# Final residual of a one-core block: added in memory by GpSimd's transfers in place of VectorE, with matmuls on constants ahead of the final sums

## Chip, core and metric

One core of a Trainium2 chip runs the whole block. The metric is the device time of one execution in microseconds: the median of the runs is 418.97 us.

## What is computed

4096 tokens of 128 numbers pass a state-space mixer and then a mixture of eight experts, of which each token uses two. Both are wrapped in a layer norm before, a layer norm after and a residual:

```
x = x + _layernorm(_L0_attn_ref(_layernorm(x), ...))          # called x2 below
x = x + _layernorm(_L0_ffn_ref(_layernorm(x), ...))           # the output

# _L0_ffn_ref: top 2 of 8 experts, softmax over the two
hidden = silu(x_flat @ wge.T) * (x_flat @ wue.T)
acc   += we[:, None] * (hidden @ wde.T)
# _layernorm: (x - mean) / sqrt(var + 1e-5), over the 128 numbers of a token
```

Everything is float32. The change touches only the last line's `x + _layernorm(...)` and the way its result reaches memory.

## The kernel before

Tokens go through in eight groups (`NT` = 8) of 512 (`TT` = 4 rows for each of the 128 partitions). `xt` in SBUF holds all groups; the mixer's residual (`c_x2`) turns it into x2 in place. Each token is then written twice, with its weight and its place, into lists in memory, one list for each expert, and the experts work through 71 tiles (`TILES`) of 128 rows of these lists. The first 48 slots (`MIDDLE`) of this stage also hold what is left of the mixer for the last groups, the rest runs as a loop. Per tile:

- SyncE (SP) loads the rows: `load_rows`, L342 to L344. It runs up to three tiles ahead of the transposes (L1395). It also writes padding rows at the eight list ends (L371, L372), with the loads of tiles 42 to 44 between them and those of 45 to 47 after.
- TensorE (PE): transpose L1395, gate and up L1404, transposes L1411, down L1421.
- ScalarE (ACT) weighs the result (L622), and GpSimd (POOL) scatters it into `results` (L444, L445) with an indirect transfer of 128 rows of 512 bytes.

The end of the program begins when all scatters have landed:

- SP loads the two results of each token, group by group, into `pair` (which lies in the buffer `w_hi`): eight loads of 512 KB, L390.
- PE adds the two for groups 1 to 7 by two float32 matmuls with the identity each, L1500, and signals `f_sum`. Each matmul of 128x512 is two instructions in the trace, one for each pass. Group 0 is added by VectorE (DVE), L1275.
- DVE takes the moments (`final_stats`: L1248, L1255) and, for two groups at a time, the root (`final_root`: L784, L722 to L743, L788, L789), with the next two groups' statistics between the root's steps; it signals `f_rs`.
- ACT normalises groups 0 to 6, one group in four instructions, L686, into two buffers by turns, `o_n` and `h_n`, and signals `f_on`. A buffer is free once DVE has added it to `xt` (`final_add`, L1271, `f_out`). Group 7 is normalised by DVE, L1289.
- SP writes each finished group of `xt` to `out`, 256 KB as 512 rows of 512 bytes, L394.

The order on each engine is that of the code; engines wait for each other by semaphores alone.

Of the kernel before, what the change touches and what calls it, by code (L numbers as in the profile page):

```python
# [27 lines left out]
ALU = mybir.AluOpType  # L28
ACT = mybir.ActivationFunctionType
AX_X = mybir.AxisListType.X  # L30

P = 128
# [3 lines left out]
TILE = 512  # L36
TT = TILE // P
J = TT * TOPK
NT = N // TILE
# [7 lines left out]
TABLES = (0, 16, 24, 32, 40, 48)  # L47
# [59 lines left out]
def step(n, unroll):  # L107
    return Step(n, n % unroll, n // unroll, unroll)
# [7 lines left out]
def wait(eng, sem, value):  # L116

    if not isinstance(value, int) or value > 0:
        eng.wait_ge(sem, value)
# [38 lines left out]
def block_kernel(nc, x, consts, vecs, proj_w, phi_b, router_w, experts, out):  # L158
    ctx = ExitStack()
    with ctx:  # L160
# [3 lines left out]
        def sem(name):  # L164
            return ctx.enter_context(nc.semaphore(name))
# [86 lines left out]
        silu, hidden = x_c, front  # L252
        h_T = sb("h_T", [P, 2, I])
        pair = w_hi[:].bitcast(F32).rearrange("p (n t k d) -> p n t k d", n=NT, k=TOPK, d=D)
        normed = [o_n[:], h_n[:, 0]]
        final_moments = [tuple(sb(f"{n}_f{q}", [P, 2 * TT] + tail) for n, tail in (("moments", [2]), ("rs", []), ("nm", [])))
                         for q in range(2)]

# [24 lines left out]
        def bank_free(eng, sem, t, alone):  # L283
# [11 lines left out]
            c_sq c_inv c_hn c_prod c_o c_rs2 c_on c_x2 c_x2_stat c_rs3 c_rows rows_free c_rT_mm c_rT c_logits_mm c_margin c_onehot c_count  # L295
            c_slot c_tanh c_weight tables
            m_xT m_xhi m_meta m_xlo m_gate_mm m_up_mm m_silu m_h m_hT m_h_out m_y_mm m_y m_dest
            scatter_carried carried fixed f_first f_sum f_stat f_moments f_rs f_on f_on_last f_out stored""".split()
        S = namedtuple("Semaphores", names)(*(sem(n) for n in names))

        scattered = [sem(f"scattered{k}") for k in range(2)]
# [1 line left out]
        m_loaded = [sem(f"m_loaded{k}") for k in range(4)]  # L303
        m_sent = [sem(f"m_sent{k}") for k in range(SENDS)]
        f_loaded = [sem(f"f_loaded{k}") for k in range(NT)]

        def total(t):

            return ps_total[t] if t else first_total
# [8 lines left out]
        @block.sync  # L318
        def _(sp):
            xg = x.rearrange("(g p) d -> p g d", p=P)  # L320
            sp.dma_start(vec[:], vecs).then_inc(S.vec_in, 16)
            sp.dma_start(con[:, 0:L], consts[:, 0:L]).then_inc(S.time_in, 16)
            sp.dma_start(xt[:, 0:TT, :], xg[:, 0:TT, :]).then_inc(S.x0, 16)
            sp.dma_start(xt[:, TT:2 * TT, :], xg[:, TT:2 * TT, :]).then_inc(S.x1, 16)
            sp.dma_start(con[:, L:], consts[:, L:]).then_inc(S.con_in, 16)
            sp.dma_start(pw[:], proj_w).then_inc(S.consts_in, 16)
            sp.dma_start(pb, phi_b).then_inc(S.consts_in, 16)
            sp.dma_start(rw[:], router_w).then_inc(S.consts_in, 16)
            sp.dma_start(xt[:, 2 * TT:, :], xg[:, 2 * TT:, :]).then_inc(S.xrest, 16)

            def weights_in(t):
                wait(sp, S.split_lo, t.n - 1)
                sp.dma_start(raw[:, t.mod * GU:(t.mod + 1) * GU], experts[:, bass.ds(t.n * RAW, GU)]).then_inc(raw_in[t.mod], 16)
                sp.dma_start(w_down[:, bass.ds(t.n, 1)].rearrange("p e c d -> p (e c d)"),
                             experts[:, bass.ds(t.n * RAW + GU, I)]).then_inc(S.down_in, 16)

            in_line(NT, 2, lambda at: weights_in(at(0)))


            def load_rows(t):  # L340
                wait(sp, S.m_xT, t.n - 3)
                at = sp.value_load(tile_row[0:1, bass.ds(t.n, 1)], min_val=0, max_val=LISTS - P)  # L342
                wait(sp, m_sent[t.mod % SENDS], (ring(t, SENDS)[1] - 1) * 16)
                sp.dma_start(x_in[:, t.mod, :], lists[bass.ds(at, P), :]).then_inc(m_loaded[t.mod % 4], 16)  # L344


            def list_landed(listed):

                done = (listed + 1) // 2 if listed % 2 else listed // 2
                sp.wait_ge(scattered[(listed - 1) % 2], 16 * J * done)  # L350

            list_landed(LISTED - 1)
            list_landed(LISTED)
            sp.wait_ge(S.tables, 1)
            for t in range(8):
                load_rows(step(t, UNROLL))
            sp.wait_ge(S.pads, 1)
            sp.dma_start(lists[SPARE_AT:LISTS, :].rearrange("(k p) c -> p k c", p=P),
                         pad_rows[:, E:E + SPARE, :]).then_inc(S.padded, 16)
            for t in range(8, TABLES[1]):  # L360
                load_rows(step(t, UNROLL))

            for k in range(1, 5):
                list_landed(LISTED + k)
                sp.wait_ge(S.tables, k + 1)
                for t in range(TABLES[k], min(TABLES[k + 1], MIDDLE - 6)):
                    load_rows(step(t, UNROLL))

            sp.wait_ge(S.ends, 1)
            for e in range(E):  # L370
                end = sp.value_load(list_end[0:1, e:e + 1], min_val=0, max_val=SPARE_AT - P)  # L371
                sp.dma_start(lists[bass.ds(end, P), :], pad_rows[:, e, :]).then_inc(S.padded, 16)  # L372
                if e % 2 and e < E - 1:
                    load_rows(step(MIDDLE - 6 + e // 2, UNROLL))
            for t in range(MIDDLE - 3, MIDDLE):
                load_rows(step(t, UNROLL))

            sp.wait_ge(S.tables, 6)
            sp.wait_ge(S.padded, 16 * (E + 1))
            for k in range(2):  # L380
                sp.wait_ge(scattered[k], 16 * J * NT // 2)

            pipeline(sp, TILES, 4, UNROLL, lambda at: load_rows(at(0)) if at(0) else None, done=MIDDLE)


            for k in range(SENDS):
                sp.wait_ge(m_sent[k], 16 * ((TILES - 1 - k) // SENDS + 1))
            pairs = results[0:PAD_DEST, :].rearrange("(g p k) d -> p g k d", p=P, k=TOPK)
            for t in range(NT):
                sp.dma_start(pair[:, t], pairs[:, t * TT:(t + 1) * TT, :, :]).then_inc(f_loaded[t], 16)  # L390
            groups = out.rearrange("(g p) d -> p g d", p=P)
            for t in range(NT):
                sp.wait_ge(S.f_out, t + 1)
                sp.dma_start(groups[:, t * TT:(t + 1) * TT, :], xt[:, t * TT:(t + 1) * TT, :]).then_inc(S.stored, 16)  # L394
            sp.wait_ge(S.stored, 16 * NT)

        @block.gpsimd
        def _(pool):
# [76 lines left out]

            between(drain, expert_slot)
            pipeline(pool, TILES, 4, UNROLL, expert_slot, done=MIDDLE)


        @block.scalar  # L480
        def _(act):
# [198 lines left out]
            for t in range(NT - 1):  # L680
                _, rs, nm = final_moments[t // 2 % 2]
                act.wait_ge(S.f_rs, t // 2 + 1)
                wait(act, S.f_out, t - 1)
                for k in range(TT):
                    col = t % 2 * TT + k
                    last = nc.scalar.activation(normed[t % 2][:, k, :], total(t)[:, k, :], ACT.Identity,  # L686
                                                bias=nm[:, col:col + 1], scale=rs[:, col:col + 1])
                last.then_inc(S.f_on, 1)

        @block.vector  # L690
        def _(dve):
# [573 lines left out]
                wait(dve, S.f_on, 2 * (q - 1))  # L1265
                scale_shift(moments, n, rs[:], nm[:], S.f_rs)

            def final_add(t):
                dve.wait_ge(S.f_on, t + 1)
                at = xt[:, t * TT:(t + 1) * TT, :]  # L1270
                vec_.tensor_tensor(at, at, normed[t % 2], ALU.add).then_inc(S.f_out, 1)  # L1271

            dve.wait_ge(S.c_on, NT)
            dve.wait_ge(f_loaded[0], 16)
            vec_.tensor_tensor(first_total, pair[:, 0, :, 0, :], pair[:, 0, :, 1, :], ALU.add).then_inc(S.f_first, 1)  # L1275
# [1 line left out]
            final_stats(0, no_gap)  # L1277
            for q in range(NT // 2):
                final_root(q, (lambda gap, q=q: final_stats(q + 1, gap)) if q + 1 < NT // 2 else nothing)
                if q:  # L1280
                    final_add(2 * q - 2)
                    final_add(2 * q - 1)
            t = NT - 1
            _, rs, nm = final_moments[t // 2 % 2]
            dve.wait_ge(S.f_rs, NT // 2)
            dve.wait_ge(S.f_out, NT - 2)
            for k in range(TT):
                col = t % 2 * TT + k
                last = vec_.tensor_scalar(normed[t % 2][:, k, :], ps_total[t][:, k, :], rs[:, col:col + 1], nm[:, col:col + 1],  # L1289
                                          ALU.mult, ALU.add)  # L1290
            last.then_inc(S.f_on_last, 1)
            final_add(t - 1)
            dve.wait_ge(S.f_on_last, 1)
            at = xt[:, t * TT:(t + 1) * TT, :]
            vec_.tensor_tensor(at, at, normed[t % 2], ALU.add).then_inc(S.f_out, 1)

        @block.tensor
        def _(pe):
            def x_T(t):
# [194 lines left out]
            pipeline(pe, TILES, 4, UNROLL, expert_slot, done=MIDDLE)  # L1494

            pe.wait_ge(S.m_y, TILES)
            for t in range(1, NT):
                pe.wait_ge(f_loaded[t], 16)
                for k in range(TOPK):
                    last = pe.matmul(ps_total[t], ident, pair[:, t, :, k, :], start=(k == 0), stop=(k == TOPK - 1))  # L1500
                last.then_inc(S.f_sum, 1)
# [33 lines left out]
```

## Time and profile before

| what | value |
|---|---|
| runs | 417.96, 418.97, 419.5 us |
| profiled execution, its own time | 419.92 us |
| its span (first to last instruction) | 418.1 us |
| busy share PE, DVE, ACT, POOL | 78%, 70%, 58%, 43% |
| mean granted clock of TensorE | 0.92 |
| last result of the experts on ACT | 381.69 to 382.06 us |
| first load of `pair` issued | 384.89 us |
| first matmul of the sums | 390.38 us |
| first and last store issued | 404.4 and 415.1 us |

The span starts with the first instruction of the profiled execution and ends with its last; the 1.8 us between span and own time lie around it. The granted clock is given as a share of 2.4 GHz, so that 0.50 is the level of 1.2 GHz and 1.00 that of 2.4 GHz. An engine that is idle costs something only if the end waits for it: of interest here are the 36 us after the last expert result, where no other work is left to hide anything.

### The profile page before, as it was taken

The numbers are of one execution on the slowest core, as the hardware profiler recorded it, in microseconds if no ns is written. First come the engines' busy times: TensorE is split into PE (matmuls) and PEld (weight loads), VectorE is DVE, ScalarE is ACT, GpSimd is POOL, SyncE is SP. The second block draws the span as 40 slices with busy tenths as digits, with TensorE's granted clock in tenths as the row PEclk, the third lists the DMA queues.
The fourth block names the chain that finished last, engine by engine and source line by source line (L and its number), as shares of the span: only waits on it lengthen the run. The fifth ranks groups of instructions, "written<-read, shape, count | busy, mean of one in ns | idle before, by whom it ended". The sixth has DMA issues, their size and how long they took to land.

```text
span 418.1 us, 8053 instructions
## 1 busy us (share of the span) xinstructions
PE 328.1 (78%) x1977; PEld 269.2 (64%) x1977; DVE 293.7 (70%) x1128; ACT 243.5 (58%) x666; POOL 178.1 (43%) x245
## 2 busy tenths in 40 slices
PE   0658086939494878999999999999999999994670
PEld 0236082818282666978798879788888888883230
DVE  5899999999999987678694876857333333330396
ACT  3753337575757466585865686756666666662054
POOL 0000000056575636834685477578764434434000
PEclk9999576887888699999999999999999999999595
DMA  7622020113130013111211122223421111101935
GB/s 220 220 75 76 0 78 6 69 19 110 20 109 19 32 38 97 50 44 44 62 52 51 41 66 64 53 59 90 110 78 51 40 53 52 38 28 32 353 94 151
DMA packets 30108, 30.77 MB, mean 74 GB/s; under 512 B 4352, under 2 KB 24832, under 8 KB 30064
## 3 DMA queue, kind: packets, MB, share of 16 engines
q1 hardware_dynamic: 25744, 21.33, 18.1%
q0 software_dynamic: 4320, 8.92, 6.5%
q8 instruction: 19, 0.31, 0.3%
q14 instruction: 25, 0.20, 0.2%
HBM read 18.23 MB, written 12.01 MB: 72 GB/s over the span
## 4 chain that ended last, share of the span: by engine, by line
PE 57%; DVE 25%; issue 7%; ACT 7%; DMA 2%; POOL 0%; SPq 0%; DVEq 0%; POOLq 0%; ACTq 0%
PE ps L1404 21%; PE ps L1421 14%; PE ps L1411 7%; PE ps L1313 3%; DVE g L836 3%; DVE rot L816 3%; PE ps L1500 3%; DVE stats L772 3%; ACT h_n L533 2%; PE ps L1337 2%; PE ps L1338 2%; PE ps L1324 2%; PE ps L1395 1%; DVE front L1229 1%; PE ps L1354 1%
## 5 line engine op out<-in xcount | busy, mean ns | idle before, releaser
L414 POOL DMA_INDIRECT lists<-rows,slot_u x64 | 81.8, 1278 | 19.6 <-issue 19.2
L445 POOL DMA_INDIRECT results<-y_out,x_in x71 | 71.3, 1004 | 12.7 <-POOL carrier L444 10.2
L1421 PE MATMUL ps<-w_down,h_T 128*128 x568 | 75.2, 275 | 0.9 <-ACT y_out L622 0.9
L1229 DVE TENSOR_TENSOR front<-ps,x_c 128x512 f32<-128x512 f32 x71 | 49.0, 690 | 33.9 <-PE ps L1404 28.5
L1421 PEld LDWEIGHTS ps<-w_down,h_T 128*128 128x128 f32 x568 | 69.0, 192 | 1.3 <-issue 1.3
L1404 PE MATMUL ps<-w_hi,pb_hi 128*128 x142 | 62.3, 439 | 5.0 <-DVE front L1229 5.0
L617 ACT ACTIVATE h_T<-ps 128x512 f32<-128x512 f32 x71 | 43.1, 607 | 31.7 <-PE ps L1411 31.6
L1223 DVE TENSOR_TENSOR pb_rows<-ps,pb_hi 128x128 fp32r<-128x128 f32 x71 | 20.5, 288 | 55.8 <-ACT pb_hi L607 55.6
L1404 PE MATMUL ps<-w_lo,pb_hi 128*128 x142 | 56.1, 395 | 0.0
L1404 PE MATMUL ps<-w_hi,pb_rows 128*128 x142 | 56.0, 394 | 0.0
L612 ACT ACTIVATE x_c<-ps 128x512 f32<-128x512 f32 x71 | 43.2, 609 | 19.5 <-PE ps L1404 19.2
L1411 PE MATMUL ps<-con,front 128*128 128x128 f32 x284 | 42.5, 272 | 0.0
L1411 PEld LDWEIGHTS ps<-con,front 128*128 128x128 f32 x284 | 35.4, 141 | 9.7
L444 POOL TENSOR_TENSOR carrier<-con 128x1 f32<-128x1 f32 x71 | 14.1, 199 | 64.0 <-ACT y_out L622 63.2
L1313 PE MATMUL ps<-x_c,pw 128*128 128x512 f32 x48 | 27.5, 717 | 15.3 <-issue 14.6
L406 POOL TENSOR_SCALAR rows<-tanh 128x4 f32<-128x4 f32 x16 | 3.1, 217 | 84.7 <-ACT tanh L562 84.6
L622 ACT ACTIVATE y_out<-ps,x_in 128x128 f32<-128x128 f32 x71 | 26.6, 375 | 20.2 <-PE ps L1421 19.9
L1404 PEld LDWEIGHTS ps<-w_hi,pb_hi 128*128 128x128 f32 x142 | 26.9, 190 | 10.1 <-issue 6.7
L1404 PEld LDWEIGHTS ps<-w_hi,pb_rows 128*128 128x128 f32 x142 | 26.6, 187 | 6.4
L1337 PE MATMUL ps<-con,back 128*128 128x128 f32 x128 | 28.3, 307 | 1.5 <-DVE back L816 1.5
L1404 PEld LDWEIGHTS ps<-w_lo,pb_hi 128*128 128x128 f32 x142 | 26.9, 190 | 3.1
L1313 PEld LDWEIGHTS ps<-x_c,pw 128*128 128x128 f32 x48 | 10.0, 224 | 27.7 <-issue 27.7
(172 smaller groups left out, 662.6 us busy)
## 6 DMA issues: line engine op xcount, KB each, us to landing
x_in<-lists SPq DMA_DIRECT2D x71, 65.0 KB, 1.9
raw<-experts SPq DMA_DIRECT2D x8, 512.0 KB, 3.9
w_hi<-results SPq DMA_DIRECT2D x8, 512.0 KB, 7.3
w_down<-experts SPq DMA_DIRECT2D x8, 256.0 KB, 4.4
out<-xt SPq DMA_DIRECT2D x8, 256.0 KB, 2.5
results<-y_out,x_in POOLq DMA_INDIRECT x71, 2.3
lists<-rows,slot_u POOLq DMA_INDIRECT x64
lists<-raw SPq DMA_DIRECT2D x8, 65.0 KB
```

The lines of the kernel that those rows point to most:

```text
L414: nc.gpsimd.indirect_dma_start(lists, bass.IndirectOffsetOnAxis(ap=slot_u[:, t.mod, j:j + 1], axis=0), rows[:, t.mod, j // TOPK, j % TOPK, ...
L445: nc.gpsimd.indirect_dma_start(results, bass.IndirectOffsetOnAxis(ap=x_in[:, t.mod, DEST:DEST + 1].bitcast(U32), axis=0), y_out[:, t.mod % ...
L612: nc.scalar.activation(silu[:, t.mod % 2, :], ps_gu(t, 0), ACT.Silu).then_inc(S.m_silu, 1)
L617: nc.scalar.activation(h_T[:, t.mod % 2, :], ps_hT(t), ACT.Copy).then_inc(S.m_h_out, 1)
L622: nc.scalar.activation(y_out[:, t.mod % SENDS, :], ps_y, ACT.Copy, scale=x_in[:, t.mod, WEIGHT:WEIGHT + 1]).then_inc(S.m_y, 1)
L1223: vec_.tensor_tensor(e_lo[:, t.mod % 2, :], ps_eT, e_hi[:, t.mod % 2, :].bitcast(F32), ALU.subtract).then_inc(S.m_xlo, 1)
L1229: vec_.tensor_tensor(hidden[:, t.mod % 2, :], ps_gu(t, 1), silu[:, t.mod % 2, :], ALU.mult).then_inc(S.m_h, 1)
L1313: last = pe.matmul(at, pw[:, first:first + D], x_c[:, t.mod, :], start=True, stop=True)
L1337: pe.matmul(at, back[:, c, tok], centre, start=True, stop=False)
L1404: last = pe.matmul(ps_gu(t, which), a[:, t.mod % 2, :], b[:, cols], start=(k == 0), stop=(k == 2))
L1411: last = pe.transpose(ps_hT(t)[:, c * P:(c + 1) * P], hidden[:, t.mod % 2, c * P:(c + 1) * P], ident)
L1421: last = pe.matmul(ps_y, h_T[:, t.mod % 2, c * P:(c + 1) * P], w_down_cols[:, bass.ds(col + c * D, D)], start=(c == 0), stop=(c == IC - 1))
```

## The change

x2 of each group is written to `out` by SP during the expert stage: five stores stand between the row loads of tiles 33 to 41, three after the loads of tiles 45 to 47. In the end part, DVE adds no residual and SP stores nothing. Instead GpSimd issues, for each normalised group, a transfer that adds it to `out` in memory (512 rows of 512 bytes, `accum_op`). ACT and DVE normalise into four buffers by turns; a buffer is free when its transfer has landed (`added`). Nine float32 matmuls on constants, 128x512 each, whose result nobody reads, stand on PE between the last expert tile and the sums.

```
-        normed = [o_n[:], h_n[:, 0]]
+        normed = [o_n[:], h_n[:, 0], h_n[:, 1], xn]
...
+            def residual_out(t):
+                sp.wait_ge(S.c_x2, t + 1)
+                sp.dma_start(groups[:, t * TT:(t + 1) * TT, :], xt[:, t * TT:(t + 1) * TT, :]).then_inc(S.x2_out, 16)
...
                     load_rows(step(t, UNROLL))
+                    if t >= TABLES[3]:
+                        if t % 2:
+                            residual_out((t - TABLES[3]) // 2)
...
                 load_rows(step(t, UNROLL))
+                residual_out(t - (MIDDLE - NT))
...
-            for t in range(NT):
-                sp.wait_ge(S.f_out, t + 1)
-                sp.dma_start(groups[:, t * TT:(t + 1) * TT, :], xt[:, t * TT:(t + 1) * TT, :]).then_inc(S.stored, 16)
-            sp.wait_ge(S.stored, 16 * NT)
+            sp.wait_ge(S.x2_out, 16 * NT)
+            for k in range(len(normed)):
+                sp.wait_ge(added[k], 16 * NT // len(normed))
...
+            pool.wait_ge(S.x2_out, 16 * NT)
+            for t in range(NT):
+                if t < NT - 1:
+                    pool.wait_ge(S.f_on, t + 1)
+                else:
+                    pool.wait_ge(S.f_on_last, 1)
+                nc.gpsimd.dma_start(groups[:, t * TT:(t + 1) * TT, :], normed[t % 4], accum_op=ALU.add).then_inc(added[t % 4], 16)
...
-                wait(act, S.f_out, t - 1)
+                wait(act, added[t % 4], t // 4 * 16)
...
-                if q:
-                    final_add(2 * q - 2)
-                    final_add(2 * q - 1)
...
-            dve.wait_ge(S.f_out, NT - 2)
+            dve.wait_ge(added[t % 4], t // 4 * 16)
...
             pe.wait_ge(S.m_y, TILES)
+            for _ in range(9):
+                pe.matmul(ps_total[0], ident, con[:, C_ID:C_ID + TILE], start=True, stop=True)
```

On PE, at the end of the program (L1500, after the change L1506, are the sums; `con` is the constants), before:

```order
L1421 MATMUL ps<-w_down,h_T 128x128
L1500 MATMUL ps<-w_hi,con 128x512 [waits f_loaded1,m_y]
L1500 MATMUL ps<-w_hi,con 128x512
L1500 MATMUL ps<-w_hi,con 128x512 [waits f_loaded2]
L1500 MATMUL ps<-w_hi,con 128x512
```

and after:

```order
L1425 MATMUL ps<-w_down,h_T 128x128
L1502 MATMUL ps<-con 128x512 [waits m_y]
L1502 MATMUL ps<-con 128x512 x8
L1506 MATMUL ps<-w_hi,con 128x512 [waits f_loaded1]
L1506 MATMUL ps<-w_hi,con 128x512
L1506 MATMUL ps<-w_hi,con 128x512 [waits f_loaded2]
L1506 MATMUL ps<-w_hi,con 128x512
```

The nine matmuls need only the last expert result, not the loads.

On DVE, the end of the queue before the change (`rs_f` and `nm_f` are the factors that `f_rs` releases):

```order
L788 TENSOR_TENSOR rs_f<-y_,root_scale 128x8 [waits f_on,ln4_step]
L789 SCALAR_TENSOR_TENSOR nm_f<-moments_f,y_ 128x8
L1271 TENSOR_TENSOR xt<-xt,o_n 128x512 [waits f_on]
L1271 TENSOR_TENSOR xt<-xt,h_n 128x512 [waits f_on]
L1289 TENSOR_SCALAR h_n<-ps,rs_f,nm_f 128x128 [waits f_out,f_rs]
L1289 TENSOR_SCALAR h_n<-ps,rs_f,nm_f 128x128 x3
L1271 TENSOR_TENSOR xt<-xt,o_n 128x512 [waits f_on]
L1295 TENSOR_TENSOR xt<-xt,h_n 128x512 [waits f_on_last]
```

and after (`front` holds the fourth buffer):

```order
L805 TENSOR_TENSOR rs_f<-y_,root_scale 128x8 [waits f_on,ln4_step]
L806 SCALAR_TENSOR_TENSOR nm_f<-moments_f,y_ 128x8
L1298 TENSOR_SCALAR front<-ps,rs_f,nm_f 128x128 [waits added3,f_rs]
L1298 TENSOR_SCALAR front<-ps,rs_f,nm_f 128x128 x3
```

The additions are gone, and group 7's normalisation waits for group 3's transfer (`added3`) where it waited for a VectorE addition.

On GpSimd, the end of the queue after the change (before, the scatter of L445, now L454, was its last instruction):

```order
L453 TENSOR_TENSOR carrier<-con 128x1 [waits carried,m_y]
L454 DMA results<-y_out,x_in 10112x128
L494 DMA out<-o_n 128x4x128 [waits f_on,x2_out]
L494 DMA out<-h_n 128x4x128 [waits f_on] x2
L494 DMA out<-front 128x4x128 [waits f_on]
L494 DMA out<-o_n 128x4x128 [waits f_on]
L494 DMA out<-h_n 128x4x128 [waits f_on] x2
L494 DMA out<-front 128x4x128 [waits f_on_last]
```

Eight transfers stand behind the last scatter, in the order of the groups.

## Rows read from the trace of the kernel before

**Rows 1.** The page's first line
```profile
span 418.1 us, 8053 instructions
```

**Rows 2.** Stages: us; busy of PE, PEld, DVE, ACT, POOL; clock; DMA share; GB/s
```profile
382.00:385.00 3.00, 0.00 (x0) 0.00 (x0) 0.00 (x0) 0.06 (x1) 1.17 (x2) 1.00 0.14 44
385.00:388.80 3.80, 0.00 (x0) 0.00 (x0) 0.00 (x0) 0.00 (x0) 0.00 (x0) 0.53 0.65 216
...
390.40:395.20 4.80, 4.80 (x6) 2.13 (x7) 1.04 (x7) 0.00 (x0) 0.00 (x0) 0.50 1.09 349
395.20:400.00 4.80, 4.80 (x12) 2.06 (x11) 3.62 (x34) 0.00 (x0) 0.00 (x0) 0.97 0.75 238
```

**Rows 3.** Chain that ended last, from 390 us: start, us, what
```profile
390.38 11.36 PE ps L1500 x20
...
403.74 1.20 DVE xt L1271 x2
...
408.02 1.20 DVE xt L1271 x2
409.22 0.09 DVE var_e L784
...
411.10 0.08 DVE nm_f L789
...
412.49 1.37 DVE h_n L1289 x4
```

**Rows 4.** Timeline, 390 to 407 us: start, us, instruction [idle before it]
```profile
391.36 0.34 PEld L1500 LDWEIGHTS ps<-w_hi,con 128*128 128x128 f32 x1 [0.52 <-issue]
392.21 0.34 PEld L1500 LDWEIGHTS ps<-w_hi,con 128*128 128x128 f32 x1 [0.52 <-issue]
...
395.98 0.19 PEld L1500 LDWEIGHTS ps<-w_hi,con 128*128 128x128 f32 x1 [0.24 <-issue]
396.41 0.19 PEld L1500 LDWEIGHTS ps<-w_hi,con 128*128 128x128 f32 x1 [0.24 <-issue]
...
398.33 0.30 DVE L1248 BATCH_NORM_STATS2 stats<-ps 128x6 f32<-128x128 f32 x1 [0.53 <-PE ps L1500]
...
400.35 1.65 ACT L686 ACTIVATE o_n<-o,nm_f,rs_f 128x128 f32<-128x128 f32 x4 [18.29 <-DVE nm_f L789]
...
404.44 1.51 ACT L686 ACTIVATE o_n<-ps,nm_f,rs_f 128x128 f32<-128x128 f32 x4 [1.07 <-DVE xt L1271]
...
405.83 1.52 ACT L686 ACTIVATE h_n<-ps,nm_f,rs_f 128x128 f32<-128x128 f32 x4
```

**Rows 5.** The loads of `pair`: issues (ns min/median/max, first and last start), landing
```profile
L390 SPq DMA_DIRECT2D w_hi<-results x8: 382/519/1409, 384.9 to 390.3; - x8
...
DMA to landing us min/median/max: 3.9/7.3/8.9
```

**Rows 6.** GpSimd's scatters of L445: issue in ns, and us from issue to landing
```profile
L445 POOL DMA_INDIRECT results<-y_out,x_in x71: 984/987/1961, 173.5 to 382.5; - x71
...
DMA to landing us min/median/max: 2.2/2.3/3.3
```

**Rows 7.** SP's stores to `out`: issue and landing; GB/s in 40 slices, 403 to 418.1 us
```profile
L394 SPq DMA_DIRECT2D out<-xt x8: 372/372/382, 404.4 to 415.1; - x8
...
DMA to landing us min/median/max: 2.3/2.5/2.6
...
GB/s 0 0 0 0 0 0 251 281 286 288 271 12 0 0 0 0 0 168 274 303 288 286 71 0 0 50 278 305 285 289 182 0 30 279 302 282 292 204 0 0
```

**Rows 8.** Row loads: us to landing; SP's from tile 45, PE's transpose of it, SP's wait
```profile
x_in<-lists SPq DMA_DIRECT2D x71, 65.0 KB, 1.9
...
298.89 12.35 SPq L344 DMA_DIRECT2D x_in<-lists  x8
...
301.38 0.27 PE L1395 MATMUL ps<-con,x_in 128*128 128x128 f32 x1
...
SPq L371 <- DVE list_end L1218: 0.3, 1, 0.3
```

More of the change, by code:

```diff
@@ L297, in block_kernel @@
             m_xT m_xhi m_meta m_xlo m_gate_mm m_up_mm m_silu m_h m_hT m_h_out m_y_mm m_y m_dest
-            scatter_carried carried fixed f_first f_sum f_stat f_moments f_rs f_on f_on_last f_out stored""".split()
+            scatter_carried carried fixed f_first f_sum f_stat f_moments f_rs f_on f_on_last x2_out""".split()
         S = namedtuple("Semaphores", names)(*(sem(n) for n in names))
@@ L305, in block_kernel @@
         f_loaded = [sem(f"f_loaded{k}") for k in range(NT)]
+        added = [sem(f"added{k}") for k in range(len(normed))]
+        groups = out.rearrange("(g p) d -> p g d", p=P)
         def total(t):
@@ L390, in _ @@
                 sp.dma_start(pair[:, t], pairs[:, t * TT:(t + 1) * TT, :, :]).then_inc(f_loaded[t], 16)
-            groups = out.rearrange("(g p) d -> p g d", p=P)
-            for t in range(NT):
-                sp.wait_ge(S.f_out, t + 1)
-                sp.dma_start(groups[:, t * TT:(t + 1) * TT, :], xt[:, t * TT:(t + 1) * TT, :]).then_inc(S.stored, 16)
-            sp.wait_ge(S.stored, 16 * NT)
+            sp.wait_ge(S.x2_out, 16 * NT)
+            for k in range(len(normed)):
+                sp.wait_ge(added[k], 16 * NT // len(normed))
         @block.gpsimd
@@ L682, in _ @@
                 act.wait_ge(S.f_rs, t // 2 + 1)
-                wait(act, S.f_out, t - 1)
+                wait(act, added[t % 4], t // 4 * 16)
                 for k in range(TT):
                     col = t % 2 * TT + k
-                    last = nc.scalar.activation(normed[t % 2][:, k, :], total(t)[:, k, :], ACT.Identity,
+                    last = nc.scalar.activation(normed[t % 4][:, k, :], total(t)[:, k, :], ACT.Identity,
                                                 bias=nm[:, col:col + 1], scale=rs[:, col:col + 1])
@@ L1266, in final_root @@
                 scale_shift(moments, n, rs[:], nm[:], S.f_rs)
[L1268 to L1271, printed above, removed]
             dve.wait_ge(S.c_on, NT)
@@ L1285, in _ @@
             dve.wait_ge(S.f_rs, NT // 2)
-            dve.wait_ge(S.f_out, NT - 2)
+            dve.wait_ge(added[t % 4], t // 4 * 16)
             for k in range(TT):
                 col = t % 2 * TT + k
-                last = vec_.tensor_scalar(normed[t % 2][:, k, :], ps_total[t][:, k, :], rs[:, col:col + 1], nm[:, col:col + 1],
+                last = vec_.tensor_scalar(normed[t % 4][:, k, :], ps_total[t][:, k, :], rs[:, col:col + 1], nm[:, col:col + 1],
                                           ALU.mult, ALU.add)
             last.then_inc(S.f_on_last, 1)
[L1292 to L1295, printed above, removed]
         @block.tensor
```

## Prediction

> **What bounds the kernel now.** I read the chain that ended last first, from its end backwards, then the stages with their clock, then the timeline of the last 36 us. Of the span of 418.1 us [rows 1] the change can shorten only the part after the expert stage: up to there PE has the next tile waiting, and the change takes nothing from it. In the end part the reader sees three things one behind the other. First, PE waits for the loads of the pairs until 390.38 us [rows 3]. It was idle meanwhile, and the granted clock, 1.00 (2.4 GHz) just after the experts, was 0.53 between 385 and 388.8 us and still 0.50 (1.2 GHz) in the first 4.8 us of the sums [rows 2]. One pass of a sum takes 0.85 us there (391.36 to 392.21) and 0.43 us once the clock is back (395.98 to 396.41) [rows 4]. Second, DVE carries both the statistics and the additions: each pair of groups is added by two instructions, 1.20 us on the chain, and the rounds are 4.28 us apart (403.74 to 408.02) [rows 3]. ACT stands between them and waits: 1.07 us ahead of 404.44 for a buffer that DVE had not yet added [rows 4]. Third, DVE's last work from 412.49 [rows 3] and the last store, issued at 415.1 and landed about 2.5 us later [rows 7], at 417.6; the span ends 0.5 us behind that.
>
> **The matmuls on constants.** They start when the last expert result is out, at about 382.1, with the clock still at 1.00 [rows 2]. Nine matmuls are 18 passes; 18 x 0.43 = 7.7 us, so they end at 389.8, in PE's idle time and 0.6 us before the first load lets the sums start at 390.38. They cost nothing as long as that wait covers them. With the clock kept up the 28 passes of the sums take 28 x 0.43 = 12.0 us instead of 14.8, and group g's sum ends at 390.4 + 1.71 g: group 3 at 395.5, group 5 at 398.9, group 7 at 402.4. The loads allow it: the first lands at 384.9 + 3.9 = 388.8, the last at 390.3 + 8.9 = 399.2 [rows 5], 1.49 us apart, less than the 1.71 us of a sum.
>
> **What leaves DVE.** Eight additions leave. A round without them is 4.28 - 1.20 = 3.1 us, less than the 3.4 us that PE needs for two sums, so PE sets the first three rounds. From group 3's first statistic at 398.33 to ACT's start at 400.35 there are 2.0 us [rows 4], and the statistic starts 0.3 us after the sum has ended. So the factors come out 2.3 us behind the sums of groups 3, 5 and 7: at 397.8, 401.2 and 404.7. The last root has no statistics beside it; it took from 409.22 to 411.18 [rows 3], 2.0 us, and is out at 406.7 instead. ACT starts a group every 1.39 us (404.44 to 405.83) [rows 4] and is done 1.5 us after a start: groups 0 to 6 are normalised at 399.5, 400.9, 402.7, 404.1, 406.2, 407.6 and 409.0. With four buffers ACT no longer waits for the neighbour. What is late next is ACT's group 6, and GpSimd.
>
> **What GpSimd takes over.** This is the term that the trace does not show: no direct transfer of GpSimd and no adding one is in it. The nearest row is the scatter, 0.99 us to issue 128 rows of 512 bytes [rows 6]; the new transfer has 512 such rows. Lower bound of the distance p between two issues: as the scatter with a gap of 0.15 us, 1.14 us. Upper bound: four times the rows, four times the issue, 4 x 0.99 + 0.3 = 4.25 us. I take 1.5 us, near the lower end, because a scatter looks up a place for every row, and these rows lie at regular distances, so the cost of one row should be the smaller part of what it pays. From issue to landing, lower bound: the scatter's 2.3 us [rows 6] plus 0.7 us for three more times 64 KB at the stores' 283 GB/s [rows 7], 3.0 us. Upper bound: 5 us, for a destination that is read before it is written. I take 3.6 us.
> With p = 1.5 GpSimd issues at 399.6, 401.1, 402.8, 404.3, 406.3, 407.8, 409.3 and 410.8. Group 7 is DVE's: it waits for group 3's transfer (404.3 + 3.6 = 407.9), takes 1.37 us [rows 3] and is ready at 409.3, before GpSimd is free. The last transfer lands at 410.8 + 3.6 = 414.4, and with the same 0.5 us behind it the span is 414.9 us.
> The new wait of SP on `added` has nothing behind it. Behind ACT's wait for a buffer stand its own next groups; group 4 needs group 0's transfer, landed at 403.2, before 404.7. GpSimd's first wait, for the early stores, is over some 90 us before.
>
> **What moves into the expert stage.** Eight stores, 0.37 us each on SP's queue [rows 7] and about 0.93 us of the transfer engines each (262144 bytes at 283 GB/s). The x2 of a group is ready long before its store's turn, so no new wait stands in front of the row loads. The tight place is the list ends: the store behind tile 41 stands ahead of a wait of 0.3 us [rows 8], so it pushes the following work by 0.1 us. Tile 45 is loaded at 298.89 for a transpose at 301.38 [rows 8], and a load lands after 1.9 us: 0.5 us remain. I charge nothing; without that cover it would be 0.4 us, once.
>
> **The sum.** 418.1 - 414.9 = 3.2 us less, in a profiled execution of 419.92 us, so 416.7 for that. The profiled execution stands 0.95 us above the median of 418.97 us; the same difference off the median gives 415.8 us. Bounds of this case: with p = 1.14 and 3.0 us to landing, ACT sets the pace (group 6 issued at 409.1, group 7 at 410.3), the span is 413.8 and the median 414.6; with 5 us to landing the span is 416.3 and the median 417.2.
>
> **Rivals.**
> *GpSimd becomes the bound* (slower). Above p = 1.6 the eight issues stand in a row from 399.55, and the span is 399.55 + 7p + (p + 2.1) + 0.5 = 402.15 + 8p. It decides at p = 2.0 us, where the span is 418.1 again. At 2.7 us it is 423.8 (median 424.6), with four times the scatter's issue 436.2 (median 437). For it: four times the rows, and the scatter's issue already reached 1.96 us once [rows 6]. Against it: looking up places falls away, and the large DVE instructions of the end part leave with the additions.
> *The adding transfers are the bound* (no change). A store takes 0.93 us of the transfer engines [rows 7]. If reading the destination halves that pace, 1.86 us a group: the first lands at 399.6 + 4.1, seven more behind it, 416.7, the span is 417.2 and the median 418.1.
> The Trainium skill, "Collectives: The Full Stack", section "The bandwidth ceiling: the fold count and why AG ≠ RS ≠ AR", has this rule: an addition on the way needs two reads for each write, and so runs at half the pace of a copy. No transfer of this trace shows it; by that rule this rival is the case, and the time is 418.1 instead of 415.8 us.
> *The matmuls on constants run at half clock* (slower). 18 x 0.85 = 15.4 us would end at 397.5, the sums would start 7.1 us late, the last issue come at 417.7 and the span be 421.8 (median 422.7). Against it: the clock is at 1.00 when they start and nothing lets PE rest.
>
> **How the numbers follow.** Forecast 415.8 us, chance 0.48; GpSimd as the bound 0.30, of which 0.04 falls near p = 2.0, within half a per cent; the transfers' pace 0.16; half clock 0.03; a slip in the expert stage 0.03, of which half is too small to be seen. About 0.5% is what a measurement of this kernel can tell from no change, that is 2.1 us: the forecast's own range, 414.6 to 417.2, lies almost wholly below 416.9, and faster has 0.48, the same 0.21 (0.04 + 0.16 + 0.01), slower 0.31 (0.26 + 0.03 + 0.02). For 8 in 10 the range goes from 414.0 (GpSimd cheaper than the scatter) up into the first rival, to p = 3.0 with 427; what is above that, the far part of that rival, has about 0.12.
>
> **What the changed profile would show.** The granted clock between 385 and 395 us at 1.00 instead of 0.50, and the last sum at about 402.4. ACT's group 0 at 397.8 and group 6 at about 409. GpSimd's issues to `out`: their duration is the number on which all hangs; at 1.2 us the forecast holds, from 1.8 us on it is wrong. Their time to landing, 3.0 to 5 us, tells the second rival. ACT waiting for a transfer at group 4, or DVE idle for long ahead of group 7, would mean a slow transfer. A hole in PE's work around 300 us would mean that the early stores cost something.

## The result, and the profile after

The changed kernel takes 421.37 us (median of 6 runs, 420.71 to 422.52), the kernel before 418.75 us beside it: ratio 1.0067, 95% interval 1.0053 to 1.008. It is slower, by 0.7%, where 415.8 us were forecast. The profiled execution took 421.67 us.

The page's first line, the granted clock in 40 slices, and the line of the new transfers in the list of issues (KB each, us to landing):

```profile
span 419.8 us, 8089 instructions
...
PEclk9999576888868799999999999999999999999985
...
out<-h_n POOLq DMA_DIRECT2D x4, 256.0 KB, 5.2
```

The stages of the end part, with the columns of [rows 2]:

```profile
385.00:390.40 5.40, 5.14 (x12) 1.92 (x11) 1.37 (x5) 0.00 (x0) 0.00 (x0) 1.00 0.78 246
390.40:395.20 4.80, 4.78 (x11) 2.11 (x12) 2.89 (x23) 0.00 (x0) 0.00 (x0) 1.00 1.09 351
...
405.00:410.00 5.00, 0.00 (x0) 0.00 (x0) 1.49 (x10) 4.43 (x12) 3.45 (x3) 0.54 1.38 153
410.00:419.80 9.80, 0.00 (x0) 0.00 (x0) 1.37 (x4) 0.09 (x1) 2.57 (x2) 0.50 0.90 100
```

The clock is at 1.00 where [rows 2] had 0.53 and 0.50: that step came as forecast. What is new stands in the last two rows: the transfers run, and from 410 us on hardly any engine works.

The timeline of the end part (start, us, instruction, idle before it and what ended it):

```profile
382.14 7.99 PE L1502 MATMUL ps<-con 128*128 128x512 f32 x18 [0.46 <-ACT y_out L639]
...
390.42 12.35 PE L1506 MATMUL ps<-w_hi,con 128*128 128x512 f32 x28 [0.28 <-DMA w_hi<-results]
...
397.96 1.65 ACT L703 ACTIVATE o_n<-o,nm_f,rs_f 128x128 f32<-128x128 f32 x4 [15.87 <-DVE nm_f L806]
...
400.23 1.42 POOL L494 DMA_DIRECT2D out<-o_n  x1 [16.74 <-ACT o_n L703]
...
405.07 1.50 ACT L703 ACTIVATE o_n<-ps,nm_f,rs_f 128x128 f32<-128x128 f32 x4 [0.77 <-DMA out<-o_n]
...
408.58 1.51 ACT L703 ACTIVATE h_n<-ps,nm_f,rs_f 128x128 f32<-128x128 f32 x4 [0.21 <-DMA out<-h_n]
...
410.11 1.37 DVE L1298 TENSOR_SCALAR front<-ps,rs_f,nm_f 128x128 f32<-128x128 f32 x4 [3.35 <-DMA out<-front]
...
411.77 1.28 POOL L494 DMA_DIRECT2D out<-front  x1
```

ACT starts its first final group at 397.96 where [rows 4] had 400.35. Then ACT waits for a transfer ahead of groups 4, 5 and 6, and VectorE for 3.35 us ahead of group 7. The last transfer is issued at 411.77.

How the program ends: the last wait of SP and the drain with which GpSimd closes its queue (start in us, durations in ns), after:

```profile
L160 POOLq DRAIN  x1: 7846/7846/7846, 411.7 to 411.7; - x1
L160 SPq COMPARE_BRANCH  x1: 38/38/38, 417.3 to 417.3; - x1
```

and before:

```profile
L160 POOLq DRAIN  x1: 5377/5377/5377, 382.1 to 382.1; - x1
L160 SPq COMPARE_BRANCH  x1: 38/38/38, 417.7 to 417.7; - x1
```

In both kernels SP's last wait is over within 0.4 us of the same time. Before, GpSimd had been closed since 387.5; after, its drain lasts until 411.7 + 7.8 = 419.5 us, and the program ends with it.

The early stores cost nothing visible: ACT's last expert result starts at 381.72 us in this trace, at 381.69 before. From 250 to 320 us PE is busy for 69.05 us in this trace and for 69.04 before, so there is no new hole in its work.

### The profile page after: what moved, and what is told of

Read it like the earlier page. It is cut to its first block, busy times and chain, and to the rows that moved or that the text cites. A ratio compares the mean times of both kernels' runs of the same rounds, so it can differ in the third digit from the quotient of the medians.

```text
span 419.8 us, 8089 instructions
## 1 busy us (share of the span) xinstructions
PE 334.8 (80%) x1995; PEld 272.9 (65%) x1995; DVE 289.0 (69%) x1120; ACT 243.6 (58%) x666; POOL 188.9 (45%) x253
## 4 chain that ended last, share of the span: by engine, by line
PE 56%; DVE 22%; ACT 8%; issue 7%; DMA 4%; POOL 1%; POOLq 0%; SPq 0%; ACTq 0%; DVEq 0%
PE ps L1408 21%; PE ps L1425 14%; PE ps L1415 7%; PE ps L1317 3%; DVE g L853 3%; DVE rot L833 3%; DVE stats L789 3%; ACT h_n L550 2%; PE ps L1341 2%; PE ps L1342 2%; PE ps L1328 2%; PE ps L1399 1%; DVE front L1246 1%; PE ps L1506 1%; DMA out<-h_n 1%
## 5 line engine op out<-in xcount | busy, mean ns | idle before, releaser
L423 POOL DMA_INDIRECT lists<-rows,slot_u x64 | 82.1, 1283 | 19.6 <-issue 19.2
L454 POOL DMA_INDIRECT results<-y_out,x_in x71 | 71.0, 1000 | 12.6 <-POOL carrier L453 7.4
L1341 PE MATMUL ps<-con,back 128*128 128x128 f32 x128 | 28.9, 313 | 1.5 <-DVE back L833 1.5
L1342 PE MATMUL ps<-con,back 128*128 128x128 f32 x128 | 28.3, 308 | 0.0
```

The costliest lines, as they stand in the source:

```text
L423: nc.gpsimd.indirect_dma_start(lists, bass.IndirectOffsetOnAxis(ap=slot_u[:, t.mod, j:j + 1], axis=0), rows[:, t.mod, j // TOPK, j % TOPK, ...
L454: nc.gpsimd.indirect_dma_start(results, bass.IndirectOffsetOnAxis(ap=x_in[:, t.mod, DEST:DEST + 1].bitcast(U32), axis=0), y_out[:, t.mod % ...
L1341: pe.matmul(at, back[:, c, tok], centre, start=True, stop=False)
L1342: last = pe.matmul(at, back[:, 3 - c, tok], neg_centre if c == 0 else centre, start=False, stop=True)
```

## The experiments

Times are medians; each ratio is to the kernel before on the same chip.

**The nine matmuls alone, in the kernel before.**

```
             pe.wait_ge(S.m_y, TILES)
+            for _ in range(9):
+                pe.matmul(ps_total[0], ident, con[:, C_ID:C_ID + TILE], start=True, stop=True)
```

> The kernel before plus the nine matmuls on constants, nothing else. Theory (the clock's part of the prediction holds by itself): the sums run at 1.00 from 390.4 us, ACT's first final group starts at 397.9 instead of 400.35, and since VectorE with its additions (rounds of 4.3 us) is slower than the sums (3.4 us) the whole rest moves by the same 2.4 us: 416.3 us. Rival (the earlier sums are lost again because VectorE's additions set the end): 418 to 418.7 us.

Measured: 416.42 us, ratio 0.9936 (0.9923 to 0.9949). The chain of this kernel has the same additions in the same rounds as [rows 3], 3 us earlier (its experts also ended some 0.4 us earlier in this execution):

```profile
400.79 1.20 DVE xt L1271 x2
...
405.07 1.21 DVE xt L1271 x2
```

So the clock is worth 2.35 us by itself, and the rest of the change costs 421.37 - 416.42, about 5 us.

**The changed kernel without them.**

```
-            for _ in range(9):
-                pe.matmul(ps_total[0], ident, con[:, C_ID:C_ID + TILE], start=True, stop=True)
```

> The changed kernel without the nine matmuls. Theory (eight adding transfers run one after the other at about 1.8 us each from the first on and set the end): the first starts 2.4 us later and so does the end, 423.8 us. Rival (the end hangs on something that does not start with the sums): 421.4 us as with them.

Measured: 423.93 us, ratio 1.0122 (1.0105 to 1.0139). That is 2.6 us above the changed kernel: the end follows the start of the sums. By itself this does not tell what runs without a gap from there on.

**Copies instead of additions.** The output then lacks the residual.

```
-                nc.gpsimd.dma_start(groups[...], normed[t % 4], accum_op=ALU.add).then_inc(added[t % 4], 16)
+                nc.gpsimd.dma_start(groups[...], normed[t % 4]).then_inc(added[t % 4], 16)
```

> The changed kernel, its eight last transfers issued by GpSimd as plain copies instead of additions (the output then lacks the residual). Theory (the second read of the addition makes the transfer slow): issue stays near 1.28 us, landing falls from 5.2 to about 3.2 us, nothing waits for a buffer, the last is issued at 410.5 and lands at 413.7; with 2.5 us of GpSimd's end behind it the span is 416.2, the time 417.8 us. Rival (any transfer that GpSimd issues is that slow): landing stays at 5 us and the time at 421.4.

Measured: 416.69 us, ratio 0.9937 (0.9919 to 0.9955), 1.1 us below the expectation. The issues and landing of GpSimd's transfers in this run, then GB/s in 40 slices of 0.5 us from 400 us, and the packets, MB and share of the 16 transfer engines' time in these 20 us:

```profile
L494 POOL DMA_DIRECT2D out<-h_n x4: 750/751/782, 401.9 to 410.0; - x4
...
DMA to landing us min/median/max: 2.7/2.7/3.1
...
GB/s 0 0 0 0 197 287 172 287 107 0 254 270 0 311 213 0 0 287 238 57 295 172 123 279 164 311 172 0 0 0 0 0 0 0 0 0 0 0 0 0
...
q0 software_dynamic: 640, 2.10, 35.3%
```

The same for the changed kernel:

```profile
L494 POOL DMA_DIRECT2D out<-h_n x4: 1274/1283/1694, 401.3 to 410.4; - x4
...
DMA to landing us min/median/max: 4.8/5.2/5.5
...
GB/s 0 0 0 0 28 100 121 174 149 126 172 172 127 151 179 164 154 163 137 111 166 176 131 136 162 162 114 157 174 155 131 165 111 30 0 0 0 0 0 0
...
q0 software_dynamic: 4224, 2.10, 96.1%
```

And SP's eight stores in the kernel before, as a share of the 15.1 us of [rows 7]:

```profile
q1 hardware_dynamic: 4224, 2.10, 47.4%
```

GpSimd as issuer is not what is slow: a copy of 256 KB takes it 0.75 us to issue and 2.7 us to land. The addition takes 1.28 us to issue, where the expectation had it unchanged, and its transfers fill the engines without a gap from about 402 to 417, at 143 GB/s on average (2.10 MB in 14.7 us) where the copies reach 280 and more. Eight in 14.7 us are about 1.8 us each, twice the 0.93 us of a store in [rows 7]. Addition instead of copy costs 421.37 - 416.69 = 4.7 us.

The copies differ in one thing more: they went out as 640 packets, the additions as 4224. That is not what makes the additions slow. SP's stores have 4224 packets too, and theirs took 47.4% of 15.1 us, 7.2 us, like the copies' 35.3% of 20 us, 7.1 us. The additions' packets took 19.2 us for the same bytes.

What the copies leave is the end of GpSimd's queue:

```profile
L160 POOLq DRAIN  x1: 5752/5752/5752, 410.4 to 410.4; - x1
...
L160 SPq COMPARE_BRANCH  x1: 38/38/38, 413.9 to 413.9; - x1
```

SP's last wait is over at 413.9, near the 414.4 at which the prediction had the last landing; the drain lasts until 416.2, and this execution's span is 416.4.

**The same bytes in wide rows.** The transfers go to a scratch tensor with 2 KB in a row; the output is then the residual alone.

```
-                nc.gpsimd.dma_start(groups[:, t * TT:(t + 1) * TT, :], normed[t % 4], accum_op=ALU.add)
+                nc.gpsimd.dma_start(wide_rows[:, t, :], normed[t % 4].rearrange("p t d -> p (t d)"), accum_op=ALU.add)
```

> The changed kernel, its eight adding transfers aimed at a scratch tensor in memory with one row of 2 KB for each partition instead of four of 512 bytes (the output is then the residual alone). Same bytes, a quarter of the rows. Theory (the addition's pace is one of bytes, read twice): 1.8 us a group as before, about 421 us. Rival (each row of 512 bytes has its price): the pace falls towards 0.9 us, landing towards 3.2 us, and the time to about 418 us; the issue of 1.28 us would fall towards the scatter's 0.98 us.

Measured: 421.02 us, ratio 1.0045 (1.0025 to 1.0065). The issue, of the two transfers from `front`, and all landings:

```profile
L496 POOL DMA_DIRECT2D wide<-front x2: 866/869/872, 405.0 to 412.2; - x2
...
DMA to landing us min/median/max: 3.9/5.1/5.4
```

A quarter of the rows saves 0.4 us of each issue and next to nothing of the landing: the pace does not hang on the number of rows. No run changed the number of bytes.

**One adding transfer alone.** Group 0 by a transfer, the rest as before, with the matmuls. SP's stores of the other groups, the first issued at 401.2, share the engines with it.

```
+            pool.wait_ge(S.f_on, 1)
+            nc.gpsimd.dma_start(out.rearrange(...)[:, 0:TT, :], h_n[:, 1], accum_op=ALU.add).then_inc(S.added0, 16)
```

> The kernel before plus the nine matmuls, with group 0 alone added by a transfer of GpSimd, the other seven by VectorE and SP. It measures one adding transfer with nothing of its kind behind it. Theory (the 5.2 us of the changed kernel are partly queueing behind the transfer ahead): 3.5 to 4.2 us to landing. Rival (it is the transfer's own length): 4.8 us or more.

Measured: one execution, 416.12 us.

```profile
L484 POOL DMA_DIRECT2D out<-h_n x1: 1414/1414/1414, 399.4 to 399.4; - x1
...
DMA to landing us min/median/max: 4.6/4.6/4.6
```

This missed: 4.6 us lies between the two, closer to the rival. The 5.2 us are mostly the transfer's own length, and queueing adds about half a microsecond.

**A buffer for each group.**

```
-        normed = [o_n[:], h_n[:, 0], h_n[:, 1], xn]
+        normed = [o_n[:], h_n[:, 0], h_n[:, 1], xn] + [b[:, k]... for b in (u, g) for k in range(2)]
...
-                wait(act, added[t % 4], t // 4 * 16)
...
-            dve.wait_ge(added[t % 4], t // 4 * 16)
```

> The changed kernel with a buffer of its own for each of the eight normalised groups, so that ACT and VectorE wait for no transfer. Theory (the engines of the transfers, not the buffers, set the end: 1.8 us a group from the first on): ACT ends group 6 at 409.0 and the last transfer is issued at 410.5, but it still lands only at about 416.5; 420.6 us, at most 0.9 us better than the change. Rival (the waits for buffers are what made it late): last landing 410.5 + 3.6 = 414.1, 418.2 us.

Measured: 420.6 us, ratio 1.0048 (1.0031 to 1.0065). Issues to the two last buffers, all landings, and the end:

```profile
L494 POOL DMA_DIRECT2D out<-g x2: 1283/1562/1842, 409.8 to 410.5; - x2
...
DMA to landing us min/median/max: 4.6/5.4/6.3
...
L160 POOLq DRAIN  x1: 9033/9033/9033, 410.2 to 410.2; - x1
L160 SPq COMPARE_BRANCH  x1: 38/38/38, 416.9 to 416.9; - x1
```

The last issue moves from 411.77 to 410.5, and its landing time grows to as much as 6.3 us. The buffers' waits were there, but behind them stood the transfers' pace; without them 0.8 us is won between the medians, though the runs of the two kernels overlap (419.5 to 422.66 here).

**GpSimd's queue at the end: the last store of the kernel before on GpSimd**, as a plain copy.

```
-            for t in range(NT):
+            for t in range(NT - 1):
                 sp.wait_ge(S.f_out, t + 1)
...
+            pool.wait_ge(S.f_out, NT)
+            nc.gpsimd.dma_start(out.rearrange(...)[:, (NT - 1) * TT:, :], xt[:, (NT - 1) * TT:, :]).then_inc(S.stored_pool, 16)
```

> The kernel before, its last store (group 7) issued by GpSimd as a plain copy, the other seven by SP. Theory (a transfer of GpSimd costs its longer issue and, if it is the last thing, some 2 us until GpSimd's queue closes): 0.9 us for the issue and 2.0 us at the end, 421.6 us. Rival (no price at the end): 419.6 us.

Measured: 421.7 us, ratio 1.0069 (1.0048 to 1.0089).

```profile
L481 POOL DMA_DIRECT2D out<-xt x1: 816/816/816, 413.5 to 413.5; - x1
...
DMA to landing us min/median/max: 2.8/2.8/2.8
...
L160 POOLq DRAIN  x1: 4932/4932/4932, 413.5 to 413.5; - x1
L160 SPq COMPARE_BRANCH  x1: 38/38/38, 416.4 to 416.4; - x1
```

One plain transfer is enough: 2.6 us more than the 419.08 us of the kernel before beside it. It lands at 416.3 and SP's wait is over at 416.4, but GpSimd's drain lasts until 418.4, 2.1 us longer. In the changed kernel it was 417.3 and 419.5, 2.2 us.

This run does not show that the drain waits for the landing: 418.4 is also 4.1 us after the end of GpSimd's last instruction (413.54 + 0.82). In the kernel before, the last scatter was issued until 383.48 and the drain ended 4.0 us later. In the changed kernel the drain ended 6.5 us after the last issue, so there the late landing did count.

**The last two groups by VectorE and SP.**

```
+            for k, t in enumerate((NT - 2, NT - 1)):
+                sp.wait_ge(S.f_out, k + 1)
+                sp.dma_start(groups[:, t * TT:(t + 1) * TT, :], xt[:, t * TT:(t + 1) * TT, :]).then_inc(S.stored, 16)
...
-            for t in range(NT):
+            for t in range(NT - 2):
+                pool.wait_ge(S.f_on, t + 1)
```

> The changed kernel, but groups 6 and 7 are added by VectorE and stored by SP as before; GpSimd adds groups 0 to 5. Theory (two of eight slow transfers leave, and the 2.3 us that GpSimd's queue takes to close after its last landing lie beside the last stores): GpSimd's last transfer lands at about 413.8 and its queue closes at 416.2, SP's last store lands at 415.3; 417.8 us. Rival (the 2 us at the end belong to every transfer to the output, whoever issues it): about 419.5 us.

Measured: 417.97 us, ratio 0.9979 (0.9961 to 0.9996).

```profile
L160 POOLq DRAIN  x1: 7855/7855/7855, 407.6 to 407.6; - x1
...
L160 SPq COMPARE_BRANCH  x1: 38/38/38, 414.8 to 414.8; - x1
```

GpSimd still closes last (407.6 + 7.9 = 415.5), now only 0.7 us after SP.

**Additions on GpSimd itself.** Groups 0 to 5 are added in SBUF by GpSimd's own instruction, nothing in memory.

```
+            for t in range(NT - 2):
+                pool.wait_ge(S.f_on, t + 1)
+                at = xt[:, t * TT:(t + 1) * TT, :]
+                nc.gpsimd.tensor_tensor(at, at, normed[t % 4], ALU.add).then_inc(S.f_out, 1)
```

> The kernel before plus the nine matmuls and the four buffers, but the residual is added in SBUF: groups 0 to 5 by an addition on GpSimd itself (128x512), 6 and 7 by VectorE; all stores by SP. No adding transfer and no early store. Theory (what the change gains in clock and on VectorE is kept if the slow transfers and GpSimd's closing leave): ACT ends group 6 at 409.0, the last store is issued at 409.8 and the span is 412.8 us: 413.5 us. Rival (GpSimd's additions are slow, 2 us each from 399.6 on, or hold up VectorE): 416 to 418 us.

Measured: 417.68 us, ratio 0.9963 (0.9949 to 0.9977). This missed by 4 us. The timeline shows why; its last line is GpSimd's drain:

```profile
398.77 0.29 DVE L1255 BATCH_NORM_STATS2 stats<-ps 128x6 f32<-128x128 f32 x1
398.82 1.26 POOL L485 TENSOR_TENSOR xt<-xt,o_n 128x512 f32<-128x512 f32 x1 [16.10 <-ACT o_n L693]
...
398.98 1.12 DVE L744 TENSOR_TENSOR t<-t,var_e 128x8 f32<-128x8 f32 x1
...
400.24 1.24 DVE L747 SCALAR_TENSOR_TENSOR half<-t 128x8 f32<-128x8 f32 x1
...
404.19 0.29 DVE L1255 BATCH_NORM_STATS2 stats<-ps 128x6 f32<-128x128 f32 x1
...
404.40 1.06 DVE L747 SCALAR_TENSOR_TENSOR half<-t 128x8 f32<-128x8 f32 x1
...
409.98 1.26 POOL L485 TENSOR_TENSOR xt<-xt,h_n 128x512 f32<-128x512 f32 x1
...
L160 POOLq DRAIN  x1: 5318/5318/5318, 409.9 to 409.9; - x1
```

GpSimd's addition is not slow, 1.26 us. But a step of VectorE's root on 128x8, 0.15 us elsewhere in this trace, takes 1.12 us beside the first addition and 1.24 us beside the second. The trace shows VectorE held up: beside GpSimd's additions five such steps, each with two inputs in SBUF, are 0.4 to 1.1 us longer than elsewhere, 4.4 us together, about as much as the miss. The statistic at 404.19, with its one input in PSUM, keeps its 0.29 us beside GpSimd's third addition. "SBUF — State Buffer" of the Trainium skill, section "Who interferes with whom", has the rule: a VectorE instruction with two inputs in SBUF contends with a GpSimd instruction that reads SBUF. The trace agrees.

GpSimd's drain here ends at 415.2, again 4.0 us after its last instruction (409.98 + 1.26), with no transfer of its own outstanding. So it is not transfers alone that make GpSimd close late.

**Four groups in memory, four by VectorE and SP.** The version that the others point to, with a buffer for each group and VectorE's four additions behind its last root.

```
+            for t in range(NT // 2, NT):
+                sp.wait_ge(S.f_out, t - NT // 2 + 1)
+                sp.dma_start(groups[...], xt[...]).then_inc(S.stored, 16)
...
-            for t in range(NT):
+            for t in range(NT // 2):
+                pool.wait_ge(S.f_on, t + 1)
```

> Groups 0 to 3 added in memory by GpSimd's transfers, groups 4 to 7 by VectorE and stored by SP as before; nine matmuls, eight buffers. Theory (the slow transfers cost nothing where they and the closing of GpSimd's queue end beside later work, and VectorE keeps the rounds without additions): last transfer issued at 404.3, landed at 410, queue closed at 412.3; VectorE's factors at 406.7, its last addition at 410.5, last store landed at 413.0, span 413.5: 415.0 us, against 416.4 us for the matmuls alone. Rival (the transfers beside the stores slow each other, or VectorE is held up by GpSimd): 416.5 us or more.

Measured: 415.08 us, ratio 0.9917 (0.9894 to 0.9939): better than both kernels, and by 1.3 us than the matmuls alone (414.65 to 415.71 us against 415.97 to 416.98).

```profile
403.78 1.27 POOL L493 DMA_DIRECT2D out<-front  x1
...
406.56 3.48 SPq L403 DMA_DIRECT2D out<-xt  x4
...
L160 POOLq DRAIN  x1: 7737/7737/7737, 403.8 to 403.8; - x1
L160 SPq COMPARE_BRANCH  x1: 38/38/38, 412.6 to 412.6; - x1
```

The same slow transfers and the same drain are there, but the drain ends at 411.5, a microsecond before SP's last wait. How much of the 1.3 us the transfers give, and how much the buffers and the later additions, no run separates.

## Why the prediction was wrong

The time lies inside the range of 414 to 427 us, but on the other side of no change than the forecast, and not by the mechanism to which most of the slower side was given. That the range holds it is luck: its upper part was made for a slow issue. Step by step:

- *The matmuls on constants* were right: 7.99 us in the trace against 7.7, the sums from 390.42 to 402.77, where 402.4 was forecast, and 2.35 us by the first experiment.
- *What leaves DVE* was right: ACT's first group at 397.96 against 397.8, and the factors of the last root were written from 406.5, against 406.7.
- *The issue on GpSimd*, on which the prediction hung all, was right too: 1.28 us, and 1.39 us from the seventh issue to the eighth, against "I take 1.5 us" for issue and gap. The first rival, which needs 2.0 us and more, is refuted.
- *The landing* was the first failed step. "I take 3.6 us" measured 4.8 to 5.5, above the upper bound of 5 us in part, and the transfers were not let to set the pace. They do, at about 1.8 us a group: the second rival, worked out with 1.86 us and given a chance of 0.16. So "group 4 needs group 0's transfer, landed at 403.2, before 404.7" failed too: it landed at 405.0 (400.23 + 4.8), and ACT waited 0.77 us. VectorE's wait ahead of group 7, forecast to end at 407.9, ended at 410.11. Even that rival fell 2.6 us short, with a span of 417.2 against 419.8, most of it by the end that it shares with the forecast. Beside it stood the rule of the Trainium skill, "Collectives: The Full Stack", section "The bandwidth ceiling: the fold count and why AG ≠ RS ≠ AR", that an addition needs two reads for each write and runs at half the pace of a copy; the page states it for the reduce step of a ring of ranks. The trace agrees in the size of the effect, 1.8 against 0.93 us a group; which part of the transfer is slow no run shows.
- *The end* was the second failed step: "with the same 0.5 us behind it". Behind the last landing stood 2.5 us, most of them GpSimd's drain. The trace before showed a drain of GpSimd of 5.4 us, beside the loads of `pair`, where it cost nothing; the step overlooked that the change moves GpSimd's last work to the end of the program.

The sum of the misses is the miss: the last issue came at 411.77 instead of 410.8 (1.0 us, the waits for buffers and a first issue 0.6 us late), it took 5.5 instead of 3.6 us to land (1.9 us), and 2.5 instead of 0.5 us followed (2.0 us): 4.9 us, the span of 419.8 less the forecast 414.9. The other 0.7 us between 415.8 and 421.37 lie in the step from the profiled execution to the median: 0.3 us in the changed kernel, where the forecast took over 0.95 us. The runs bear the two failed steps out: plain copies win 4.7 us and leave only the drain, and a single transfer of GpSimd at the end of the kernel before costs 2.6 us, longer issue included. Two small slips in the recorded sums change nothing: 18 x 0.85 is 15.3 and not 15.4, and the lower bound of 413.8 us gives a median of 414.7 and not 414.6.

What stays open: why the adding transfer is slow (its second read, or the addition), and what GpSimd does in its drain.

## What to carry to other kernels

Before work moves to another queue, look at how that queue ends: a drain that is hidden in the middle of a kernel becomes part of the time when that queue's work is the last thing. An adding transfer frees an engine but occupied the transfer engines twice as long as a store here, and it lost as the last step: eight groups cost about 5 us more than the matmuls alone. Four groups with other work behind them came with a gain of 1.3 us, of which the transfers' own share is not shown. And keeping TensorE busy through a wait for a load was worth 2.35 us for nine matmuls.

## What the runs showed of the hardware

- GpSimd issued a plain copy of 256 KB, sent as 80 packets, in 0.75 us, less than its scatter of 128 rows (0.99 us, [rows 6]); adding cost 1.28 us for 512 rows (528 packets) and 0.87 us for 128 rows of 2 KB.
- Adding in memory ran at 143 GB/s on average and landed 4.6 us after issue even without another addition beside it; plain stores ran at 283 GB/s and landed after 2.5 us.
- GpSimd's drain ended 4.0 to 4.1 us after its last instruction (the kernel before, the last store on GpSimd, additions on GpSimd itself); where its transfers landed later, it ended 2.1 to 2.3 us after the last landing (one adding transfer, the changed kernel, plain copies).
- An addition on GpSimd of 1.26 us held up a VectorE step of 0.15 us, with two inputs in SBUF, to 1.12 us.
